# Deeper tile rings, sliced output products and a table on another engine, in a Mamba and routed-expert kernel on one core

**Trace summary.** The page is one execution under the profiler, slowest core; times in us unless marked ns, Lnnn a source line. Parts: engine busy times, 40 slices in busy tenths (PEclk is TensorE's granted clock), DMA queues, the critical chain, the costliest instruction groups (busy, mean ns, idle before and its releaser), DMA issues. The chain is left out here.

```text
span 1805.5 us, 31537 instructions
## 1 busy us (share of the span) xinstructions
PE 1625.6 (90%) x9744; PEld 1293.8 (72%) x9745; DVE 1209.3 (67%) x2818; ACT 709.8 (39%) x1419; POOL 483.6 (27%) x483
## 2 busy tenths in 40 slices
PE   6899999999998999999999999999999995877776
PEld 5678787768777787777777877687777774656655
DVE  6767676767676686858586767676767764545544
ACT  4444444343534344444443444434353430222221
POOL 1202122221313131303040212113131307265655
PEclk9899999999999999999999999999999996988888
DMA  4000202020202020201111020202020205377775
GB/s 137 24 24 25 71 19 77 17 79 1 94 1 96 1 94 1 95 1 62 33 49 48 27 68 23 74 3 92 1 94 1 71 1 178 105 234 235 220 228 181
DMA packets 97500, 130.18 MB, mean 72 GB/s; under 512 B 12796, under 2 KB 83967, under 8 KB 97216
## 3 DMA queue, kind: packets, MB, share of 16 engines
q1 hardware_dynamic: 77664, 75.43, 14.1%
q0 software_dynamic: 19680, 52.79, 8.1%
HBM read 75.41 MB, written 53.81 MB: 72 GB/s over the span
## 5 line engine op out<-in xcount | busy, mean ns | idle before, releaser
L506 PE MATMUL yout<-gm,xct 128*128 128x512 f32 (+3 forms) x1024 | 297.6, 448 | 0.7 <-issue 0.7
L506 PEld LDWEIGHTS yout<-gm,xct 128*128 128x128 f32 x1024 | 185.3, 197 | 112.2 <-issue 69.9
L1109 POOL DMA_INDIRECT xs_dram<-xn,pos x128 | 127.1, 993 | 335.1 <-DVE pos L918 301.0
L822 DVE SCALAR_TENSOR_TENSOR xc<-xc,convs,yout 128x512 f32<-128x512 f32 x128 | 95.6, 747 | 160.8 <-PE yout L506 158.0
L778 DVE SCALAR_TENSOR_TENSOR xc<-yout,convs,xc 128x511 f32<-128x511 f32 (+2 forms) x192 | 143.7, 749 | 66.2 <-ACT xc L633 61.6
L778 DVE SCALAR_TENSOR_TENSOR xc<-proj,convs,xc 128x511 f32<-128x511 f32 (+2 forms) x192 | 143.8, 749 | 61.8 <-ACT xc L633 57.2
L481 PEld LDWEIGHTS level<-fac 64*128 64x128 f32 x1792 | 114.4, 194 | 67.8 <-issue 67.8
L1164 POOL DMA_INDIRECT out_x<-xc,pos x136 | 136.6, 1004 | 97.4 <-DVE pos L1080 56.6
L481 PE MATMUL level<-fac 64*128 64x64 f32 x1792 | 129.4, 285 | 27.6 <-DVE gm L810 27.6
L1094 POOL TENSOR_SCALAR var_eps<-mv 128x8 f32<-128x8 f32 x16 | 3.8, 240 | 545.3 <-DVE mv L752 545.3
L522 PE MATMUL yout<-wout_hi,gy_hi 128*128 128x256 f32 x512 | 146.9, 287 | 1.8 <-DVE res L838 1.7
(11 more groups left out here) (176 smaller groups left out, 3572.6 us busy)
## 6 DMA issues: line engine op xcount, KB each, us to landing
xn<-xs_dram SPq DMA_DIRECT2D x136, 128.5 KB, 3.0
xc<-rs_dram SPq DMA_DIRECT2D x136, 128.0 KB, 3.4
xn<-in_x SPq DMA_DIRECT2D x16, 1024.0 KB, 8.1
res<-in_x SPq DMA_DIRECT2D x16, 1024.0 KB, 5.7
out_x<-xc,pos POOLq DMA_INDIRECT x136, 3.2
xs_dram<-xn,pos POOLq DMA_INDIRECT x128
rs_dram<-res,pos POOLq DMA_INDIRECT x128, 2.4
xc<-in_ew SPq DMA_DIRECT2D x1, 2048.0 KB, 19.4
```

Of the source, the lines that this page charges most:

```text
L506: ins = pe.matmul(ps[:, j * P:L], xct[:, j, c * P:(c + 1) * P], gm[:, ab, j * L:(j + 1) * L - j * P], start=(j == 0), stop=(j == KB - 1))
L822: dve.scalar_tensor_tensor(y, y, convs[:, c, DC + 1:DC + 2], yout_bank[u % 2][:, :], ALU.mult, ALU.add).then_inc(yout_done, 1)
L1109: pool.indirect_dma_start(dst, bass.IndirectOffsetOnAxis(ap=pos[pair.par][:, q:q + 1], axis=0), rows_sb[:, q, :], None).then_inc(sent, 16)
```

**Starting point.**

| what | value |
|---|---|
| time, median of 3 runs (lowest to highest) | 1809.46 us (1806.98 to 1814.7) |
| profiled execution: its own time / its span | 1807.39 us / 1805.5 us |
| busy share of the span: PE, DVE, ACT, POOL | 90%, 67%, 39%, 27% |
| granted clock of PE over the span | 0.955 of full speed |
| stretch 100 to 1450 us (pair loop) | PE busy 1278.35 of 1350 us, DMA share 0.13 |
| stretch 1620 to 1680 us (tile loop) | PE busy 45.41 of 60 us, POOL 35.13, DMA share 0.76 at 232 GB/s |
| GpSimd's product of 128x512 in the pair loop (L1105) | 1284 ns each |

**Computes.**

```python
xn = _layernorm(x)                                        # x: (32, 512, 256)
# Mamba: projection, causal convolution of 4 taps, silu, then the state recurrence
x_in, z = split(einsum("bld,ed->ble", xn, W_in))          # 512 + 512 channels
xc  = silu(conv(x_in) + conv_b)
Bm, Cm, dt = xc @ W_x.T                                   # 64 + 64 + 1, dt through softplus
h_t = exp(A * dt_t) * h_(t-1) + x_t (B_t * dt_t);   y_t = h_t . C_t
y   = (y + xc * D) * silu(z)
attn = einsum("bld,od->blo", y, W_out)
# routed experts: the expert with the largest gate takes the token
sel = argmax(softmax(xn @ gate_w + gate_b))               # 8 experts
ffn = xn @ expert_w[sel] + expert_b[sel]                  # 256 x 256 each
out = x + attn + ffn
```

**Change tried.**

- The rings of the tile loop have 16 buffers in place of 8, in other memory, and the transposed tiles 4 in place of 2. The loops of SP, PE, VectorE and GpSimd over groups of eight tiles are written out as straight-line code. PE transposes three tiles ahead, and PE and VectorE read one table entry per tile, eight tiles ahead; SP still reads eight at a time. The load of the normalised rows no longer waits for the output of the buffer's last tile, but for its transposes and token numbers.
- In a pair step the first two output products, of 24 matmuls each, stood behind the fourth and the eighth group of exponents and the third behind the twelfth; now slices of four matmuls of the first two stand behind each of the twelve groups, and the last two products behind the ranks.
- The wide operations of the tile table (128x136) run on GpSimd, between its last full scatters and the pads, and no longer on VectorE ahead of the last step. PE and VectorE read their first eight entries within that step.

```diff
-TILE_RING = 8
+TILE_GROUP = 8
+TILE_RING = 16
+TURN_AHEAD = 3
...
-        xs_t = [xn[0][:, r, :] for r in range(TILE_RING)]
-        rs_t = [free_late[:, r * DM:(r + 1) * DM] for r in range(TILE_RING)]
-        xt_t = [free_late[:, (TILE_RING + r) * DM:(TILE_RING + r + 1) * DM] for r in range(2)]
+        xs_t = [xn[r // QB][:, r % QB, :] for r in range(TILE_RING)]
+        rs_t = [fac_flat[:, r * DM:(r + 1) * DM] for r in range(TILE_RING)]
+        xt_t = [xt_flat[:, r * DM:(r + 1) * DM] for r in range(4)]
         prod = yout_bank + level_bank
-        tok_i = [pos[0][:, r:r + 1] for r in range(TILE_RING)]
+        turned = proj_bank + stage_bank
+        tok_i = [pos[r // QB][:, r % QB:r % QB + 1] for r in range(TILE_RING)]
...
-            return nc.values_load_multi_w_load_instructions(tile_i[0:1, bass.ds(first, TILE_RING)], engines=[engine],
+            return nc.values_load_multi_w_load_instructions(tile_i[0:1, first:first + TILE_GROUP], engines=[engine],
                                                             min_val=0, max_val=most)[1]
+        def of_tile(engine, at, most):
+            return nc.values_load_multi_w_load_instructions(tile_i[0:1, at:at + 1], engines=[engine],
+                                                            min_val=0, max_val=most)[1][0]
...
-            with sp_eng.Fori(0, NT // TILE_RING - 1) as i:
-                row = of_tiles(mybir.EngineType.SP, i * TILE_RING + TILE_RING, NR - P)
-                for r in range(TILE_RING):
-                    sp_eng.wait_ge(out_sent[r], i * 16 + 16)
-                    load_xs(row[r], r)
-                    load_rs(row[r], r)
+            for first in range(TILE_RING, NT, TILE_GROUP):
+                row = of_tiles(mybir.EngineType.SP, first, NR - P)
+                for t in range(first, first + TILE_GROUP):
+                    sp_eng.wait_ge(t_turned, t - TILE_RING + 1)
+                    sp_eng.wait_ge(t_tok, t - TILE_RING + 1)
+                    load_xs(row[t - first], t % TILE_RING)
+                    sp_eng.wait_ge(out_sent[t % TILE_RING], t // TILE_RING * 16)
+                    load_rs(row[t - first], t % TILE_RING)
...
-            def product_out(n, o):
-                ab, half = o // 2, o % 2
-                if half == 0:
+            def product_out(n, o, part):
+                ab, half, s = o // 2, o % 2, part // 3
+                if half == 0 and part == 0:
                     pe.wait_ge(wout_split, 2)
                     after(pe, gated, n.count(2 * CD, (ab + 1) * CD))
-                ps = yout.begin(n, YOUT, 2 * CD + o)
-                for s in range(2):
-                    hi, lo = (blk(v[n.par], ab, 2 * half + s) for v in (gy_hi, gy_lo))
-                    k = 0
-                    for c in range(CD):
-                        for g, w in ((hi, wout_hi), (lo, wout_hi), (hi, wout_lo)):
-                            ins = pe.matmul(ps[:, s * DM:(s + 1) * DM], g[:, c, :], w[:, c, :],
-                                            start=(k == 0), stop=(k == 3 * CD - 1))
-                            k += 1
-                ins.then_inc(yout_full, 1)
+                ps = yout.begin(n, YOUT, 2 * CD + o) if part == 0 else yout_bank[(n.off * YOUT + 2 * CD + o) % 2]
+                hi, lo = (blk(v[n.par], ab, 2 * half + s) for v in (gy_hi, gy_lo))
+                terms = [(g, w, c) for c in range(CD) for g, w in ((hi, wout_hi), (lo, wout_hi), (hi, wout_lo))]
+                for k in range(part % 3 * CD, part % 3 * CD + CD):
+                    g, w, c = terms[k]
+                    ins = pe.matmul(ps[:, s * DM:(s + 1) * DM], g[:, c, :], w[:, c, :], start=(k == 0), stop=(k == 3 * CD - 1))
+                if part == 5:
+                    ins.then_inc(yout_full, 1)
...
+                if not do_ab:
+                    pe.wait_ge(table_ready, 1)
+                    col[:] = of_tiles(mybir.EngineType.PE, NT, (E - 1) * KD * DM)
...
                 for e in range(12):
                     if do_ab:
                         exponents(m, e)
-                    if do_cd and e % 4 == 3:
-                        product_out(n, e // 4)
+                    if do_cd:
+                        product_out(n, e // 6, e % 6)
                 if do_ab:
                     rank(m)
                 if do_cd:
-                    product_out(n, 3)
+                    for part in range(12):
+                        product_out(n, 2 + part // 6, part % 6)
...
             pe.wait_ge(ew_loaded, 32)
-            pe.wait_ge(table_ready, 1)
-            def turn_tile(r):
-                ps = proj_bank[r % 2]
-                pe.transpose(ps[:, 0:P], xs_t[r][:, 0:P], ident[:, :])
-                pe.transpose(ps[:, P:2 * P], xs_t[r][:, P:2 * P], ident[:, :]).then_inc(t_turned, 1)
-            with pe.Fori(0, NT // TILE_RING) as i:
-                col = of_tiles(mybir.EngineType.PE, i * TILE_RING + NT, (E - 1) * KD * DM)
-                pe.wait_ge(xs_got[0], i * 16 + 16)
-                turn_tile(0)
-                for r in range(TILE_RING):
-                    if r < TILE_RING - 1:
-                        pe.wait_ge(xs_got[r + 1], i * 16 + 16)
-                        turn_tile(r + 1)
-                    pe.wait_ge(t_copied, i * TILE_RING + (r + 1))
-                    pe.wait_ge(t_sum, i * TILE_RING + (r + 1))
-                    py = prod[r % 4]
-                    for k in range(KD):
-                        ins = pe.matmul(py[:, 0:DM], xt_t[r % 2][:, k * P:(k + 1) * P],
-                                        ew_sb[:, bass.ds(col[r] + k * DM, DM)], start=(k == 0), stop=(k == KD - 1))
-                    ins.then_inc(t_product, 1)
+            def turn_tile(t):
+                pe.wait_ge(xs_got[t % TILE_RING], t // TILE_RING * 16 + 16)
+                ps, x_t = turned[t % 4], xs_t[t % TILE_RING]
+                pe.transpose(ps[:, 0:P], x_t[:, 0:P], ident[:, :])
+                pe.transpose(ps[:, P:2 * P], x_t[:, P:2 * P], ident[:, :]).then_inc(t_turned, 1)
+            def tile_column(t):
+                return of_tile(mybir.EngineType.PE, NT + t, (E - 1) * KD * DM)
+            pe.wait_ge(stage_copied, STAGE * NPAIR)
+            for t in range(TURN_AHEAD):
+                turn_tile(t)
+            for t in range(NT):
+                if t + TURN_AHEAD < NT:
+                    turn_tile(t + TURN_AHEAD)
+                pe.wait_ge(t_copied, t + 1)
+                pe.wait_ge(t_sum, t + 1)
+                for k in range(KD):
+                    ins = pe.matmul(prod[t % 4][:, 0:DM], xt_t[t % 4][:, k * P:(k + 1) * P],
+                                    ew_sb[:, bass.ds(col[t % TILE_GROUP] + k * DM, DM)], start=(k == 0), stop=(k == KD - 1))
+                ins.then_inc(t_product, 1)
+                if t + TILE_GROUP < NT:
+                    col[t % TILE_GROUP] = tile_column(t + TILE_GROUP)
...
-            with act.Fori(0, NT // TILE_RING) as i:
-                for r in range(TILE_RING):
-                    act.wait_ge(t_turned, i * TILE_RING + (r + 1))
-                    act.activation(xt_t[r % 2], proj_bank[r % 2][:, 0:DM], ACT.Copy).then_inc(t_copied, 1)
+            with act.Fori(0, NT // TILE_GROUP) as i:
+                for r in range(TILE_GROUP):
+                    act.wait_ge(t_turned, i * TILE_GROUP + (r + 1))
+                    act.activation(xt_t[r % 4], turned[r % 4][:, 0:DM], ACT.Copy).then_inc(t_copied, 1)
...
+                if not do_ab:
+                    dve.wait_ge(table_ready, 1)
+                    col[:] = of_tiles(mybir.EngineType.DVE, 2 * NT, (E - 1) * DM)
...
-            for e in range(E):
-                ch.last()
-                ch.did(dve.scalar_tensor_tensor(e_j, tile_no, end[:, e:e + 1], e_j, ALU.is_ge, ALU.add))
-                ch.did(dve.tensor_scalar(t3, tile_no, end[:, e:e + 1], ntf[:, e:e + 1], ALU.is_ge, ALU.mult))
-                ch.last()
-                ch.did(dve.tensor_tensor(first, first, t3, ALU.add))
...
-            dve.memset(signal[:, 0:1], 0.0).then_inc(table_ready, 1)
+            ch.did(dve.tensor_scalar(gap, ntf, float(-P), float(CAP), ALU.mult, ALU.add))
+            dve.tensor_tensor_scan(end, ones_row, ntf, 0.0, ALU.mult, ALU.add).then_inc(ends_ready, 1)
...
-            dve.wait_ge(table_ready, 1)
-            with dve.Fori(0, NT // TILE_RING) as i:
-                col = of_tiles(mybir.EngineType.DVE, i * TILE_RING + 2 * NT, (E - 1) * DM)
-                for r in range(TILE_RING):
-                    dve.wait_ge(xs_got[r], i * 16 + 16)
-                    dve.tensor_copy(tok_i[r], xs_t[r][:, DM:XS_W]).then_inc(t_tok, 1)
-                    dve.wait_ge(rs_got[r], i * 16 + 16)
-                    dve.wait_ge(ew_loaded, 32)
-                    dve.tensor_tensor(rs_t[r], rs_t[r], eb_sb[:, bass.ds(col[r], DM)], ALU.add).then_inc(t_biased, 1)
-                    dve.wait_ge(t_biased, i * TILE_RING + (r + 1))
-                    dve.wait_ge(t_product, i * TILE_RING + (r + 1))
```

(102 more changed lines are left out.)

**Outcome.** Faster: a run takes 1.3% less time than it did.

The changed kernel took 1791.12 us (median of 4 runs, 1784.58 to 1794.13) against 1810.24 us for the kernel before: a ratio of 0.9869, with a 95% interval of 0.9846 to 0.9893, or 19.1 us less. The profiled execution of the changed kernel took 1784.58 us, with a span of 1782.7 us.

What follows compares the result with a forecast made beforehand. The prediction took group boundaries to bound the tile loop. Gains of 38 us there, 9 us in the pair loop and 1 us from the table move sum to 48 us: 1762 us, between 1732 and 1798.

Steps and rivals of the forecast that it cites:

- the tile loop: Loop behind the pairs: 1.70 us a tile falls to 1.42 us over 136 tiles, 38 us less.
- The pair loop: End of every pair step: slices of output products fill PE's 20.4 us wait for ScalarE's exponents, counted as 9 us gained.
- the eight table reads at the group boundary: Tile loop: PE's 2.95 us per round of reading eight entries and branching, taken to bind; straight-line code should remove it.
- GpSimd's scatters of 1.29 us: Tile loop: the floor left once the boundary is gone, 0.41 us a tile less, at most 56 us in all.
- The table on GpSimd: Before the tile loop: pads and first loads 15 to 18 us later, last step 10 us earlier; net gain 1 us.
- The other side: Tile loop: one table read blocks VectorE or PE about 1 us per tile; 1840 us in all; chance of slower 0.08.

**Why the prediction had the right direction and more than twice the gain.**

**The main cause of the outcome.** The prediction was 1762 us, 48 us less than before. The kernel became 19.1 us faster (1810.24 to 1791.12 us) because the tile loop, from its first to its last output scatter, shrank from 227.3 to 192.3 us. It did so because loads no longer wait for outputs to land: SP stood 37.1 us in such waits before and 0.2 us after. With rings of 8 and transposes one tile ahead the loop took 211.2 us, and SP's waits 18.0 us. What is left of the loop without these waits is nearly the same in the three kernels, 190 to 193 us (200 us with rings of 8 and transposes three tiles ahead). By this account SP's queue set the pace before as after, and the change took waits out of it; an edit shows it for the kernel after alone (below). In the profiles 8.7 of the 35 us were given back between the last pair's first row scatter and the first output scatter, where the tile table went to GpSimd and the rings got a longer first fill. The pair loop shows no gain.

**The tile loop: right size, wrong reason.** The prediction put the loop at 1.42 us a tile and 38 us of gain; measured were 1.424 us and 35 us. It took the eight table reads at the group boundary of PE and VectorE for what binds the loop. That step was wrong. With rings of 16 and those reads put back at every eighth tile, GpSimd scattered straight through PE's stop and the loop took 195.5 us, so reading ahead is worth 3 us at most; two kernels with this loop untouched took 191.9 and 195.9 us, so even 3 us are not clear of the variation. With rings of 8 and transposes one tile ahead, but straight-line loops and reads ahead, it took 211.2 us: the depth of the rings, together with the transposes further ahead that it allows, brings 19 us, and the straight-line loops in sum 16 us. What of these 16 us comes from the reads and what from reusing the tile buffers earlier was not tried. With rings of 8 and transposes three tiles ahead, the kernel took 1845.67 us, more than before the change, so the two sizes belong together.

**The new limit: neither the DMA engines nor GpSimd.** The prediction expected the DMA engines and GpSimd's scatters of 1.29 us to hold the loop at 1.42 us a tile. It was SP, which it had not counted: sixteen loads of 0.54 us and a gap of some 3 us for the table reads make 11.97 us per eight tiles, 1.50 us each; the first sixteen tiles are loaded ahead, hence 1.42 us on average. That this is the 1.42 us predicted is luck. With SP's reads a group ahead and without range checks the loop took 175.8 us, 1.30 us a tile, which is GpSimd's pace, and the kernel 1771.96 us. The DMA engines then ran at a share of 0.93, so the 0.85 of the changed kernel was no limit. The Trainium skill, in "DMA: Bandwidth & Descriptors", section "Issuing engines are not separate DMA queues", says that the time a sequencer takes to start a DMA is usually small relative to the DMA itself. For a single load the trace agrees, with 0.54 us of issue against 3.4 us to land. But the loads overlap and their issues add up, so in this loop SP's issue time, with its reads, is the limit.

**The pair loop: 9 us predicted, none found.** The step that failed here is that slices of the output products would fill PE's wait for the exponents. They fill the small stops, but ScalarE's exponents stand in its queue behind a gating copy that waits for VectorE (2.16 us in one step, in which PE then stands 1.64 us), and PE simply reaches that point earlier: 20.4 us of waiting before, 20.7 us after, in one stop per step instead of three. In the six kernels with slices this wait was 17.4 to 20.7 us, so they save some 3 us of it at most. The second product now ends later, and the fourth, which goes into the same buffer, has to wait until VectorE has added the second to the residual: 8.1 us instead of 1.7. With whole blocks put back the kernel took 1781.38 us, a ratio to before of 0.9849 (0.9790 to 0.9908) where the changed kernel has 0.9869 (0.9846 to 0.9893): no gain from the slices is seen.

**The table on GpSimd: 1 us of gain predicted, 8.7 us of loss in that stretch.** The stretch is the one from the last pair's first row scatter to the first output scatter. The prediction counted 36 operations at 0.4 to 0.5 us, 15 to 18 us of delay for the pads. The table took 25.5 us, since most of the compare operations took 0.74 to 0.83 us each. The prediction also took the delay to be hidden behind a last step that ended 10 us earlier. That step did end earlier: PE's last matmul of the output products began 62.4 us into the stretch, against 71.7 us before. But the first tile's load waits for the pads, and started 27 us later. PE's stop of 12.68 us turned into one of 14.6 us at the first tile. With the table back on VectorE the stretch took 82.8 us instead of 89.6, so the table is 6.8 of the 8.7 us; the kernel took 1782.63 us, which the intervals do not tell apart from the 1791.12 us. SP's queue added the rest: the sixteen tile loads, 8.6 us, stood ahead of the residual rows. With rings of 8, and eight such loads, the stretch took 85.7 and 86.2 us. The Trainium skill, in "GPSIMD Engine Reference", section "4.1 Engine selection", puts elementwise work with two inputs on GpSimd at about half of VectorE's speed and with one input at roughly line rate. The trace is near the first, with 500 ns against 301 ns on average for the 128x136 add. It does not bear out the second: comparing and multiplying one input with per-partition scalars took 934 ns on average, against 396 ns on VectorE.

**The other side.** The prediction's strongest way to a slower kernel was that a single table read would block VectorE or PE for about 1 us per tile. It did not come: with data at hand PE kept 1.08 us a tile with a read in each.

So of the predicted 48 us, the 38 us of the tile loop came out at 35; the 9 us of the pair loop did not come (it was 2.4 us longer in the profile, which its variation covers); and the 1 us of the stretch between came out as 8.7 us lost. In place of 10 us gained these last two terms show a loss, and so the gain was less than half of the forecast.

**What to carry to other kernels.**

When a loop over tiles speeds up, count the engine that only issues loads as well: its issue times and register reads per group are a floor like any engine's busy time, and no busy share shows it. Taking that engine's waits off the loop's time, in each kernel, shows whether it sets the pace. Deep rings let one engine's stop pass unseen by the others, but look-ahead in an in-order queue needs ring depth with it. Work that leaves a stalled engine must not go in front of what the next stage's first load waits for.

**What the runs showed of the hardware that was not expected.**

- Most of SP's gap of 3.17 us for eight table entries is not needed: with the read issued a group ahead and without the range checks behind it, the gap was 1.31 us, where two loads without a read between them are 0.57 us apart. Which of the two edits brought it was not tried.
- The pair loop varies from run to run by almost as much as this change moved the kernel. Two kernels with the same code in it (rings of 8 with transposes one ahead, and grouped reads) reached the last pair's first row scatter at 1504.26 and 1486.19 us, with mean granted clocks of 0.97 and 0.98 from 100 to 1470 us. That is why the tile loop is compared by its own stretch here, and why the totals of kernels that lie within 10 us of each other are not told apart.
